# One stage in place of two: the interference of the last tokens and the top network, with a Newton step for two of four reciprocals

**Trace summary.** How to read it: one execution, slowest core, us unless ns; L and a number is a source line. 1 busy time by engine, 2 the same in 40 slices (tenths; PEclk the granted TensorE clock), 3 DMA queues, 4 the chain that set the end, 5 groups by cost and what they waited for, 6 DMA issues and landing times. The chain is left out here.

```text
span 3358.6 us, 44828 instructions
## 1 busy us (share of the span) xinstructions
PE 3018.4 (90%) x16160; PEld 2611.7 (78%) x16160; DVE 1606.5 (48%) x2835; ACT 1036.9 (31%) x1794; POOL 387.3 (12%) x345
## 2 busy tenths in 40 slices
PE   7999999996999999999599999999997688882786
PEld 6888888885888778888599999999996577672775
DVE  3222222222511243111567676766765499998332
ACT  3111111110511133111455455555544423322322
POOL 1000000000111111110000000000000535353000
PEclk9999999998999999999799999999998899996898
DMA  5222222222533333321512323132231834441210
GB/s 189 72 72 72 75 72 72 72 74 74 171 97 97 97 119 113 97 87 61 175 51 70 80 59 91 50 86 64 71 79 33 194 82 94 87 81 31 95 38 6
DMA packets 364200, 285.38 MB, mean 85 GB/s; under 512 B 280048, under 2 KB 280176, under 8 KB 364016
## 3 DMA queue, kind: packets, MB, share of 16 engines
q1 hardware_dynamic: 341488, 206.97, 23.0%
q0 software_dynamic: 22656, 77.67, 6.6%
HBM read 194.40 MB, written 90.18 MB: 85 GB/s over the span
## 5 line engine op out<-in xcount | busy, mean ns | idle before, releaser
L50 PE MATMUL banks<-a_whi,a_xhi 128*128 128x512 f32 x1152 | 449.9, 391 | 24.3 <-DVE a_wlo L179 17.8
L51 PE MATMUL banks<-a_wlo,a_xhi 128*128 128x512 f32 x1152 | 448.9, 390 | 0.0
L52 PE MATMUL banks<-a_whi,a_xlo 128*128 128x512 f32 x1152 | 448.8, 390 | 0.0
L50 PE MATMUL banks<-b_ghi,b_whi 128*128 128x512 f32 x1024 | 401.9, 393 | 9.9 <-DVE b_slo L389 8.6
L51 PE MATMUL banks<-b_glo,b_whi 128*128 128x512 f32 x1024 | 398.9, 390 | 0.0
L52 PE MATMUL banks<-b_ghi,b_wlo 128*128 128x512 f32 x1024 | 398.8, 389 | 0.0
L179 DVE TENSOR_TENSOR a_wlo<-a_wraw,a_whi 128x512 fp32r<-128x512 f32 x144 | 99.6, 692 | 578.3 <-ACT a_whi L165 578.3
L50 PE MATMUL banks<-t_sx,t_whi 128*128 128x256 f32 x1024 | 297.0, 290 | 35.0 <-DVE t_wlo L827 27.3
L374 DVE TENSOR_TENSOR b_wlo<-b_wraw,b_whi 128x512 fp32r<-128x512 f32 x128 | 88.2, 690 | 444.9 <-ACT b_whi L326 444.7
L165 ACT ACTIVATE a_whi<-a_wraw 128x512 fp32r<-128x512 f32 x144 | 90.9, 631 | 669.0 <-PE banks L52 630.2
L52 PE MATMUL banks<-t_sx,t_wlo 128*128 128x256 f32 x1024 | 293.4, 287 | 0.0
(11 more groups left out here) (192 smaller groups left out, 5899.3 us busy)
## 6 DMA issues: line engine op xcount, KB each, us to landing
a_wraw<-w_first SPq DMA_DIRECT2D x144, 256.0 KB, 2.6
b_wraw<-w_second SPq DMA_DIRECT2D x128, 256.0 KB, 2.6
t_sx<-s_scr SPq DMA_DIRECT2D x64, 512.0 KB, 4.6
a_scr<-t_at SPq DMA_DIRECT2D x256, 128.0 KB, 1.9
i_ax<-a_scr SPq DMA_DIRECT2D x64, 512.0 KB, 6.0
h_scr<-a_hst POOLq DMA_DIRECT2D x72, 256.0 KB, 2.7
b_hl<-h_scr POOLq DMA_DIRECT2D x16, 1024.0 KB, 5.8
s_scr<-b_shi POOLq DMA_DIRECT2D x32, 512.0 KB, 4.3
```

Source lines behind the costliest of these rows:

```text
L50: mm(out, ahi, bhi, start=first, stop=False)
L51: mm(out, ahi, blo, start=False, stop=False)
L52: return mm(out, alo, bhi, start=False, stop=last)
```

**Old kernel.**

| | before |
|---|---|
| median of 3 runs | 3354.58 us |
| the profiled execution's own time | 3360.62 us, span 3358.6 us |
| TensorE (PE) busy | 3018.4 us, 90% |
| VectorE (DVE) busy | 1606.5 us, 48% |
| ScalarE (ACT) busy | 1036.9 us, 31% |
| GpSimd (POOL) busy | 387.3 us, 12% |

**Task.**

```python
R = einsum('bnd,ned->bne', attn_r, int_Wr) - einsum('bnd,ned->bne', attn_i, int_Wi)
I = einsum('bnd,ned->bne', attn_r, int_Wi) + einsum('bnd,ned->bne', attn_i, int_Wr)
phase = arctan2(Ii * Rj - Ri * Ij, Ri * Rj + Ii * Ij)      # all pairs i, j of the 4 vectors
f = cos(phase) * strength[..., None]
sup_r, sup_i = einsum('bijd,bjd->bd', f, R), einsum('bijd,bjd->bd', f, I)
norm = sqrt(sum(sup_r ** 2 + sup_i ** 2, -1) + 1e-08); sup_r /= norm; sup_i /= norm
mr = sup_r @ meas_Mr.T - sup_i @ meas_Mi.T
mi = sup_r @ meas_Mi.T + sup_i @ meas_Mr.T
z = gelu(ln(sqrt(mr ** 2 + mi ** 2) @ post_W.T + post_b, post_g, post_be))
h = maximum(concat([z, r_x]) @ W_top1 + b_top1, 0)   # the r_x part is computed in an early stage
h = maximum(h @ W_top2 + b_top2, 0)
y = h @ W_top3
```

**Modification.** The two stages become one block. TensorE goes on to the top network as soon as its last interference tile is made; the rest of that tile's work on VectorE and ScalarE is laid in pieces between the top's first steps. The top takes tiles of 128 tokens in steps: step e measures tile e, and does post of e-1, top one of e-2 and top two of e-3. Its weights go into places of the interference weights that are dead by then, its small buffers into those of the attention inputs and others. In every interference tile, the reciprocals of vectors 2 and 3 come from ScalarE's `Abs_reciprocal_sqrt` and a Newton step on VectorE, the first term of each weight and the copy of the strengths go to ScalarE, and instructions over both parts are merged. GpSimd's order of work stays.

```diff
 # VectorE, one interference tile
-invert(0); invert(1); unit_vector(0); unit_vector(1)
-invert(2); unit_vector(2)
-link(dve.tensor_copy(st, emb[t]))
-pair(0, 1)
-invert(3); unit_vector(3)
-pair(0, 2); pair(0, 3); pair(1, 2)
+tile.pairs_0()          # invert(0), invert(1), unit_vector(0), unit_vector(1), pair(0, 1)
+tile.refine()           # Newton step for 2 and 3
+tile.unit_vector(2)
+tile.unit_vector(3)
+tile.pairs_02(); tile.pairs_03(); tile.pairs_12(); tile.pairs_13()
 if not first:
     inverse_length(t - 1)
-pair(1, 3); pair(2, 3)
-link(dve.tensor_tensor(w, w, mag, ALU.mult))
+tile.pairs_23()         # the multiplication by mag is now in pairs_03, _13 and _23
+tile.product()
+def refine(self):
+    dve.wait_ge(seeded, self.t * 2 + 2)
+    self.link(dve.scalar_tensor_tensor(out=tt[:, :, :], in0=mag[:, 2:4, :], scalar=-1.0, in1=sqi[:, :, :],
+                                       op0=ALU.mult, op1=ALU.mult))
+    dve.scalar_tensor_tensor(out=inv[:, 2:4, :], in0=tt[:, :, :], scalar=2.0, in1=sqi[:, :, :],
+                             op0=ALU.add, op1=ALU.mult).then_inc(newton, 1)
 # ScalarE
+def seed(t):
+    act.wait_ge(mag_done, t * N + N)
+    act.activation(sqi[:, :, :], mag[:, 2:4, :], ACT.Abs_reciprocal_sqrt).then_inc(seeded, 1)
+    act.wait_ge(seeded, t * 2 + 1)
+    act.activation(sqi[:, :, :], sqi[:, :, :], ACT.Square).then_inc(seeded, 1)
+def begin(t, i, j):
+    for a, b in ((i, j), (j, i)) if j == 1 else ((i, j),):
+        act.activation(inv[:, b, :], p_of(i, j), ACT.Identity, scale=st[:, a * N + b:a * N + b + 1],
+                       bias=st[:, b * N + b:b * N + b + 1]).then_inc(w_begun, 1)
 # GpSimd, one tile: the order is as before
 add_squares(t, 2)
 fold(t - 1, 1)
-cosine(t, 0)
+cosine(t, 0, 1)
 add_squares(t, 3)
-cosine(t, 1)
-cosine(t, 2)
+for i, j in HELPED[1:]:
+    cosine(t, i, j)
 # TensorE, behind the last interference tile
+turn_sup(0)
+for e in range(TT + 3):
+    if e < TT:
+        measure(e, 0)
+    if e + 1 < TT:
+        turn_sup(e + 1)
+    if 0 <= e - 1 < TT:
+        turn_amp(e - 1)
+    if 0 <= e - 2 < TT:
+        turn_z(e - 2)
+    if 0 <= e - 3 < TT:
+        turn_r(e - 3)
+    if e < TT:
+        measure(e, 1)
+    if 0 <= e - 1 < TT:
+        post(e - 1)
+    if 0 <= e - 2 < TT:
+        top_one(e - 2)
+    if 0 <= e - 3 < TT:
+        top_two(e - 3)
 # VectorE, the last tile
+tile.pairs_0()
+pieces(NP, NP + 2 * KD)
+sup_low(0)
+tile.refine()
+tile.unit_vector(2)
+tile.unit_vector(3)
+tile.pairs_02()
+inverse_length(LAST - 1)
+sup_low(1)
+tile.pairs_03()
+pieces(NP + 2 * KD, NP + 3 * KD)
+sum_m(0)
...
-phase_interfere(nc, g)
-phase_top(nc, g)
+phase_finish(nc, g)
```

More of the change, by code:

```diff
@@ L1015, in phase_interfere, with f32, turned @@
         k01 = s.sb("k01", [P, 2])
+        ust = s.sb("ust", [P, 6])
+        umv = s.sb("umv", [P, 2])
+        usd = s.sb("usd", [P, 2])
+        y = s.sb("y", [P, TT])
+        def f32(ap):
+            return ap.bitcast(F32)
+        tx = [ef[:, b, :] for b in range(2)]
+        row = ef[:, 2:4, :].rearrange("p a n -> p (a n)")
+        sqm = ef[:, 4:6, :]
+        amp, u = ef[:, 6, :], ef[:, 7, :]
+        e_sup = [ef[:, 8 + 2 * b:10 + 2 * b, :].rearrange("p a (k x) -> p a k x", k=KD) for b in range(2)]
+        ahi, alo = whi[:, 24, :], wlo[:, 24, :]
+        zhi, zlo = whi[:, 25, :], wlo[:, 25, :]
+        rhi, rlo = whi[:, 26, :], wlo[:, 26, :]
+        z = sqi[:, 0, :]
+        yt, yj = sqi[:, 1, 0:TOP2], sqi[:, 1, TOP2:]
+        def turned(t, x):
+            w = 18 + 3 * (t % 2) + x
+            return whi[:, w, :], wlo[:, w, :]
         w_loaded = [s.sem(f"w_loaded{i}") for i in range(TR)]
@@ L1038, in phase_interfere, with zeroth, done_units, p_of @@
         stored = s.sem("stored")
-        block = s.ctx.enter_context(nc.Block())
-        raw = cs.rearrange("p a n w -> p (a n) w")
+        row_in = s.sem("row_in")
+        sup_in = [s.sem(f"sup_in{i}") for i in range(2)]
+        tx_in = [s.sem(f"tx_in{i}") for i in range(2)]
+        s_turned = s.sem("s_turned")
+        s_hi = s.sem("s_hi")
+        s_split = s.sem("s_split")
+        measured = s.sem("measured")
+        m_squared = s.sem("m_squared")
+        m_summed = s.sem("m_summed")
+        amp_done = s.sem("amp_done")
+        a_turned = s.sem("a_turned")
+        a_hi = s.sem("a_hi")
+        a_split = s.sem("a_split")
+        posted = s.sem("posted")
+        u_read = s.sem("u_read")
+        u_step = s.sem("u_step")
+        sd_done = s.sem("sd_done")
+        u_ready = s.sem("u_ready")
+        z_turned = s.sem("z_turned")
+        z_done = s.sem("z_done")
+        z_hi = s.sem("z_hi")
+        z_split = s.sem("z_split")
+        top1 = s.sem("top1")
+        t1_read = s.sem("t1_read")
+        r_turned = s.sem("r_turned")
+        r_hi = s.sem("r_hi")
+        r_split = s.sem("r_split")
+        top2 = s.sem("top2")
+        y_step = s.sem("y_step")
+        y_done = s.sem("y_done")
+        out_done = s.sem("out_done")
+        block = s.ctx.enter_context(nc.Block())
+        B_SUP, B_M, B_POST, B_TOP1, B_TOP2 = 0, 2, 4, 5, 6
+        def zeroth(t):
+            return isinstance(t, int) and t == 0
+        def done_units(t, n):
+            return t * N + (N + n + 1)
+        def p_of(i, j):
+            return pc[:, 0, :] if (i, j) in HELPED else tt[:, 0, :]
         @block.sync
@@ L1071, in _ @@
                 store(t - 2)
-            store(TT - 2)
-            store(TT - 1)
-            sp.wait_ge(stored, 16 * TT)
+            for n in range(3):
+                load(LAST, n)
+            for i in range(NP, NP + 2 * KD):
+                piece(i)
+            load(LAST, 3)
+            store(LAST - 2)
+            for i in range(NP + 2 * KD, NP + 4 * KD):
+                piece(i)
+            sp.wait_ge(a_used, LAST * N + (2 + 3))
+            sup_back(0)
+            top_x(0)
+            top_x(1)
+            sp.dma_start(row, g.row2.rearrange("o n -> (o n)").partition_broadcast(P)).then_inc(row_in, 16)
+            sp.wait_ge(a_used, LAST * N + (2 + 4))
+            sup_back(1)
+            sup_back(2)
+            for i in range(NP + 4 * KD, NP + N_TOP):
+                piece(i)
+            store(LAST - 1)
+            sup_back(3)
+            sup_back(4)
+            sup_back(5)
+            top_x(2)
+            store(LAST)
+            sup_back(6)
+            top_x(3)
+            sup_back(7)
+            for t in range(4, TT):
+                top_x(t)
+            done = g.out.rearrange("(t p) o -> p (t o)", p=P)
+            sp.wait_ge(y_done, LAST)
+            sp.dma_start(done[:, 0:LAST], y[:, 0:LAST], allow_slow_non_contiguous=True).then_inc(out_done, 16)
+            sp.wait_ge(y_done, TT)
+            sp.dma_start(done[:, LAST:TT], y[:, LAST:TT], allow_slow_non_contiguous=True).then_inc(out_done, 16)
+            sp.wait_ge(out_done, 32)
         @block.gpsimd
@@ L1125, in _, with pieces @@
                 body(t, False)
-            fold(TT - 1, 0)
-            fold(TT - 1, 1)
+            fold(LAST, 0)
+            fold(LAST, 1)
         @block.scalar
         def _(act):
+            def pieces(i0, i1):
+                for i in range(i0, i1):
+                    act.wait_ge(w_loaded[i % TR], 16 * (i // TR + 1))
+                    act.activation(whi[:, i % NP, :], wraw[:, i % NP, :], ACT.Copy).then_inc(w_hi, 1)
             def negate(t, n):
@@ L1160, in scale, with body @@
                 act.activation(sup[:, :, :], sup[:, :, :], ACT.Copy, scale=nrm[:, 2:3]).then_inc(scaled, 1)
[L1162 to L1170, removed]
+            def body(t, first):
@@ L1187, in body, with sup_high @@
+                strengths(t)
+                begin(t, 0, 1)
+                negate(t + 1, 1)
                 if not first:
                     length(t - 1)
+                begin(t, 0, 2)
+                begin(t, 0, 3)
+                negate(t + 1, 2)
+                if not first:
                     scale(t - 1)
-                if not last:
-                    negate(t + 1, 2)
-                    negate(t + 1, 3)
+            def sup_high(t):
+                for x, sign in ((0, 1), (1, 1), (1, -1)):
+                    act.wait_ge(s_turned, t * 2 + x + 1)
+                    if t >= 2:
+                        act.wait_ge(measured, 2 * (t - 1))
+                    hi = turned(t, x if sign > 0 else 2)[0]
+                    act.activation(hi, g.ps[:, B_SUP + x, :], ACT.Copy, scale=float(sign)).then_inc(s_hi, 1)
@@ new lines, in deviation, with gelu @@
+            def deviation(t):
+                act.wait_ge(u_step, t * 3 + 2)
+                act.activation(usd[:, 0:1], umv[:, 1:2], ACT.Sqrt, bias=g.eps_ln[:, :]).then_inc(sd_done, 1)
+            def gelu(t):
+                act.wait_ge(z_turned, t + 1)
+                if t >= 1:
+                    act.wait_ge(z_split, t)
+                else:
+                    act.wait_ge(newton, TT)
+                for k in range(KD):
```

(229 more changed lines are left out.)

613 lines of the change are left out of this document (235 added, 378 removed).

**Estimate beforehand.** VectorE was taken to pace the interference, with waits across engines keeping tiles at 54 us, and TensorE the top; gains of 40 + 10 + 21 + 15 = 86 us took 3354.6 to 3268 us, range 3226 to 3296.

**Outcome.** Faster: a run takes 1.6% less time than it did.

The changed kernel takes 3304.97 us (3301.66 to 3309.62 in 4 runs), beside 3358.03 us for the kernel before: ratio 0.9843, 95% interval 0.9823 to 0.9864, so some 53 us faster. The prediction was 3268 us with a range of 3226 to 3296: the direction is right, the time lies outside the range, and 53 us came where 86 were forecast.

The account below looks back on a forecast made before the run.

Parts of the forecast that it names:

- 54 us stay 54, give or take 3: Interference tile: work taken off VectorE becomes waiting across engines, so the period stays 54 us, give or take 3, over 7 periods.
- 10 us of work off VectorE and 10 + 3 us of waiting on: Interference tile: about 10 us less VectorE work, about 10 us waiting before the Newton step, some 3 us for another cosine.
- probably a table load: Interference tile, ScalarE: a probable table load, counted within about 10 us of waiting between VectorE's unit vectors and the Newton step.
- The mechanism that was named: Interference tile: Newton step waits for vector 3's magnitude, whose squares GpSimd adds only behind pair (0, 1)'s cosine; about 10 us.
- The change of stage: Between last interference tile and top: TensorE goes on with the top, so 40 of its 60.0 us idle time are gained.
- 20 of the 60 us stay, since the top's first steps share VectorE with the last tile: Start of the top: low parts of 8 pieces, then pairs between steps, leave 20 of TensorE's 60.0 us idle time standing.
- 46 forecast (10 + 21 + 15): Top: 10 us from no second weight filling, 21 from waits for low parts, 15 from a shorter last chain.
- The wait for the second filling of weights: Top: no second filling of weights is needed, 10 us gained.
- the waits for low parts of 26.4 us: Top, TensorE: with one step of slack for each layer, some 21 of the 26.4 us of waits go.
- the rest, other waits and the end: End of the top: the last chain works on 128 tokens in place of 256, about 15 us shorter.
- the matmul columns are the same: Top, TensorE: matmul columns do not change, and no gain was counted for them.
- The strongest way to the other side: Table loads and in-order waits of ScalarE and GpSimd add 13 us per tile, 91 over 7: 3360 us; slower given 0.03.

**Why the prediction was right in its direction and wrong in its size.**

**The cause of the result, outright.** The change has two effects of opposite sign. Letting the top network begin while the last interference tile is finished, in steps of 128 tokens, is worth about 102 us: with the new interference tile but two stages as before, the kernel took 3406.6 us, with both 3305.0 us. The new interference tile costs 48 us: those 3406.6 us stand against 3358.6 us for the kernel before. A tile grew from 54.0 to 61.5 us, though VectorE, which had set its pace, has 9.3 us less to do in it. The main cause is one negation on ScalarE that the change put behind work which waits for the end of the tile ahead: with that negation alone moved early again the tile took 56.3 us and the kernel 3278.0 us, 27 us less.

**The step that failed: "54 us stay 54, give or take 3".** The prediction saw that work taken off VectorE would turn into waits across engines, and that is what happened; but it took a wrong loop for the limit and so mis-sized the term by 7.5 us a tile, 49.7 us in all at the start of the eighth tile (42 in the six tiles ahead of it, 8 up to the second). Its own terms, 10 us of work off VectorE and 10 + 3 us of waiting on, make 57 and not 54; measured were 9.3 us of work off (52.2 to 42.9 us busy) and 16.8 us of idle time on. It held that the Newton step waits for GpSimd, which adds the squares of vector 3 only behind a cosine. In the trace GpSimd had finished that cosine 5 us before those squares existed, and with the two in the other order the time stayed at 3307.0 us. What closes the loop is a line of ScalarE that the change moved: the negation of vector 3's inputs went from the end of the tile ahead to behind the magnitudes of vectors 0 and 1. The magnitudes wait for the scaling of the sum, and the scaling waits for the inverse length, which VectorE issues behind five of the six pairs (four in the kernel before; the fifth takes 5.4 us, and was not moved back alone). TensorE meanwhile stood idle for 11.46 us, then took 13.9 us for vector 3, and squares, seed and Newton step came after that. The four parts, 14.9, 13.9, 7.3 and 25.3 us, fill the tile. With that negation alone moved early again the loop was cut. The move is a line of the full change, and the prediction gave it no wait.

**What was in that loop.** Taking the Newton step out (two reciprocals on VectorE again) gave 3285.4 us and 57.5 us a tile, although it adds work to VectorE. Taking two table loads of 1.28 us out of the tile gave 3282.4 us and 57.4 us. Either edit shortens the loop so far that it stops being the limit: without the Newton step VectorE waits only for two cosines of GpSimd, 6.4 us a tile, and its own order of work sets the tile; without the two loads the squares of vector 3 exist 1.3 us before GpSimd is through with the cosine ahead of them. So the 4 us a tile that either edit gave show how far the loop lay above the next limit, not what the Newton step or the loads cost in it. The prediction spoke of "probably a table load"; there were four in a tile, where a steady tile of the kernel before had none, two of them with the seed and the root of the length and two at the head of ScalarE's loop. These savings overlap with that of the negation, since all shorten one loop, and are not to be added up.

**The mechanism that was named was the second limit.** With the negation early, the tile of 56.3 us waited for the chain that the prediction described, cosine, squares of vector 3, magnitude, seed; with the two GpSimd operations swapped as well it fell to 53.3 us, and the kernel to 3264.8 us. So that chain alone would have made 56.3 us where 54 was said, at the high end of its give or take. What holds the tile at 53.3 us was not tried.

**The change of stage: right, 40 forecast, 44.4 measured.** From the eighth tile's reciprocals to the top's first turn 70.5 us became 26.1. TensorE's wait for the read-back fell from 60.0 to 15.4 us. What stays is for the first tile's sums: their transfer is issued behind weight pieces that wait for low parts on VectorE (4.9 us of work, behind a pair of the last tile), and takes 5.7 us itself. So the step "20 of the 60 us stay, since the top's first steps share VectorE with the last tile" held, by way of the queue of transfers.

**The top: mis-sized, 46 forecast (10 + 21 + 15), 58.6 measured.** The three terms were all waits, and of these 43.4 us went: TensorE's idle time from the top's first turn to the end fell from 62.7 to 19.3 us. The wait for the second filling of weights, 9.6 us, is gone (10 forecast), the waits for low parts of 26.4 us are 7.0 (21 forecast, 19.4 measured), and the rest, other waits and the end, gave 14.4 us (15 forecast). What the prediction put at nothing is TensorE's busy time, which fell by 15.2 us, from 183.9 to 168.7. In the steady part 128 tokens take 20.0 us, where a block of 256 took 52.7, half of it 26.4. The waits account for 8.0 us of a block (52.7 less 44.7 us busy); 4.7 us more came off TensorE's busy time (44.7 against two steps of 20.0), so "the matmul columns are the same" did not mean the same time. Some of it is the clock: in the next block of before, at a granted clock of 0.97 and not 0.90, TensorE was busy for 42.6 us. The steps run at 1.00. They also turn 96 matmuls of 256 columns for 128 tokens into 48 of 512 for the measurement, with half the weight loads; how the rest divides was not tried.

**The sum.** Forecast 0 + 86; measured -50 + 103 = 53. Two errors of opposite sign, 50 and 17 us, the first the larger. The strongest way to the other side, named as in-order waits and table loads that stretch the tile by 13 us, was the right danger: 7.5 us of it came true. Its weight in the range was too small: half of that stretch is 45 us, and 3268 + 45 is 3313.

**What to carry to other kernels.**

When an engine that sets the pace is relieved, write down the whole loop from one tile to the next, engine by engine in program order, before counting the gain: here a negation of 1.1 us, moved behind work that waits for the end of the tile ahead, cost 27 us of the kernel's time by itself. Look at every line that changes its place in an in-order queue, also where it is a cheap one on an engine that is 34% busy. A swap or a saving that changes nothing on one loop may be worth its full size once a longer loop is cut: the same exchange of two GpSimd operations gave 0 us before and 13 us after the negation was moved.

**What the runs showed of the hardware.**

- A loop can cost table loads that its body doesn't need. In ScalarE's loop each tile had four loads of 1.28 us, two of them at its head; entering the loop one tile later removed these two. Without the Newton step, and in the kernel before, a steady tile had none. The load took 1.28 us and the next instruction followed within 0.02 us (2926.92 to 2928.22 us). The Trainium skill (ScalarE: Activation LUTs, section "What ACT_TABLE_LOAD costs") gives 1283 ns for the load, which agrees, and some 1380 ns more for a drain, 2.66 us together; in this trace the switch costs the 1.28 us, and the measurement decides.
- GpSimd's addition of 512 elements took 1.29 us while VectorE stood idle, and 3.56 us where 2.4 us of it fell beside VectorE's product of 4096 elements with two inputs in SBUF, which itself took 4.42 us (GpSimd's timeline of the kernel after):

```profile
2903.16 3.56 POOL L1209 TENSOR_TENSOR i_mag<-i_mag,i_sqi 128x512 f32<-128x512 f32 x1 [3.82 <-ACT i_sqi L1291]
...
2924.24 1.29 POOL L1209 TENSOR_TENSOR i_mag<-i_mag,i_sqi 128x512 f32<-128x512 f32 x1 [5.09 <-ACT i_sqi L1291]
```

  The Trainium skill (GPSIMD Engine Reference, section "1. Specifications") says that the two engines share interfaces to SBUF and contend when VectorE has two inputs there; the trace agrees. The delay can fall on VectorE instead: beside the addition that starts at 2898.06 us, which took 1.27 us, two of its instructions took 2.42 us, where the two of the same form at 2892.06 us took 1.54 us. In the kernel before the addition at this place took 2.22 us, beside the two products of 2048 that the change merged into one.
- TensorE came out of an idle stretch of 11.46 us with a first matmul of 0.80 us, where after 0.85 us of idle it took 0.49 us, and 48 matmuls took 13.9 us in place of 11.2: the first 13 stood 0.43 us apart, those from 2915.2 us on 0.23 us. Over 2720 to 3000 us the granted clock was 0.90 with these waits and 0.92 with the negation early.
